# Chunked linear attention and experts on one core: the states' update as four 32x32 squares per chunk in four column blocks

**Profiler page.** How to read it: one execution, slowest core, us unless ns; L and a number is a source line. 1 busy time by engine, 2 the same in 40 slices (tenths; PEclk the granted TensorE clock), 3 DMA queues, 4 the chain that set the end, 5 groups by cost and what they waited for, 6 DMA issues and landing times.

```text
span 2027.8 us, 27700 instructions
## 1 busy us (share of the span) xinstructions
PE 2003.6 (99%) x11048; PEld 1656.6 (82%) x11048; DVE 899.4 (44%) x1792; ACT 550.3 (27%) x986; POOL 723.9 (36%) x600
## 2 busy tenths in 40 slices
PE   7999999999999999999999999999999999999998
PEld 6888888888888888888888888888888888888886
DVE  7777777767752234324333422522342224324311
ACT  6322232223242123123212312411242123123211
POOL 4555544454442224323332431432142214233211
PEclk9999999999999999999999999999999999999999
DMA  7012121202342124214233421521162125224121
GB/s 243 24 64 85 33 74 64 85 28 80 125 148 33 43 58 146 42 59 115 65 67 74 128 45 52 133 62 31 47 155 44 35 47 159 38 63 103 38 32 21
DMA packets 85501, 151.37 MB, mean 75 GB/s; under 512 B 18304, under 2 KB 18304, under 8 KB 85360
## 3 DMA queue, kind: packets, MB, share of 16 engines
q1 hardware_dynamic: 61312, 105.64, 16.2%
q0 software_dynamic: 24048, 43.76, 12.4%
HBM read 109.82 MB, written 39.53 MB: 74 GB/s over the span
## 4 chain that ended last, share of the span: by engine, by line
PE 97%; ACT 1%; issue 1%; DVE 0%; POOL 0%; DMA 0%; POOLq 0%; ACTq 0%
PE bank L1232 49%; PE bank L1496 34%; PE bank L1360 4%; PE bank L1239 2%; PE bank L1551 2%; PE bank L1286 2%; PE bank L1349 1%; PE bank L1327 1%; PE bank L1343 1%; PE bank L1260 1%; PE bank L1320 0%; PE bank L1371 0%; ACT intra_decay L679 0%; DMA out_rows<-x_res 0%; DMA ld_row<-in_L_attn_log_decay 0%
## 5 line engine op out<-in xcount | busy, mean ns | idle before, releaser
L1179 DVE SCALAR_TENSOR_TENSOR h_lo<-bank,h_hi 128x512 fp32r<-128x512 f32 x254 | 175.4, 691 | 749.7 <-ACT h_hi L826 749.4
L618 POOL DMA_INDIRECT gathered<-xn_rows,gather_row x304 | 319.7, 1052 | 478.7 <-DVE x_blocks L1045 294.0
L1232 PE MATMUL bank<-xT_hi,w_hi 128*128 128x512 f32 x1024 | 399.4, 390 | 0.7 <-issue 0.6
L1232 PE MATMUL bank<-xT_hi,w_lo 128*128 128x512 f32 x1024 | 398.7, 389 | 0.0
L1232 PE MATMUL bank<-xT_lo,w_hi 128*128 128x512 f32 x1024 | 398.7, 389 | 0.0
L1496 PE MATMUL bank<-w_hi,h_hi 128*128 128x512 f32 x1016 | 395.7, 389 | 0.3 <-DVE h_lo L1179 0.3
L1496 PE MATMUL bank<-w_hi,h_lo 128*128 128x512 f32 x1016 | 395.8, 390 | 0.0
L1496 PE MATMUL bank<-w_lo,h_hi 128*128 128x512 f32 x1016 | 395.7, 389 | 0.0
L826 ACT ACTIVATE h_hi<-bank 128x512 fp32r<-128x512 f32 x254 | 151.8, 598 | 802.3 <-PE bank L1232 802.2
L631 POOL DMA_INDIRECT out_rows<-y,add_row x80 | 128.9, 1611 | 544.9 <-ACT y L819 473.1
L1232 PEld LDWEIGHTS bank<-xT_hi,w_hi 128*128 128x128 f32 x1024 | 192.2, 188 | 42.3 <-issue 2.5
(11 more groups left out here) (203 smaller groups left out, 2339.3 us busy)
## 6 DMA issues: line engine op xcount, KB each, us to landing
raw_weights<-in_L_ffn_w SPq DMA_DIRECT2D x256, 256.0 KB, 11.5
x_in<-in_L_attn_x SPq DMA_DIRECT2D x32, 256.0 KB, 3.3
xn_rows<-xn SPq DMA_DIRECT2D x32, 256.0 KB, 2.5
x_res<-in_L_attn_x SPq DMA_DIRECT2D x32, 256.0 KB, 4.4
out_rows<-y_attn SPq DMA_DIRECT2D x28, 256.0 KB, 2.0
gathered<-xn_rows,gather_row POOLq DMA_INDIRECT x304
out_rows<-y,add_row POOLq DMA_INDIRECT x80, 5.1
attn_raw<-in_L_attn_Wq SPq DMA_DIRECT2D x4, 256.0 KB, 4.9
```

The costliest lines, as they stand in the source:

```text
L618: pool.indirect_dma_start(xg[:, nth % 2, q * P:(q + 1) * P], None, xn_pieces, bass.IndirectOffsetOnAxis(ap=gather_row[:, col, q:q + 1], ax ...
L1179: v_.scalar_tensor_tensor(lo[:, 0:n * P], h_bank[f % 2][:, 0:n * P], 0.0, hi[:, 0:n * P].bitcast(F32), ALU.max, ALU.subtract).then_inc(S[" ...
L1232: last = mm(dest, at(left[l], t), at_r(right[r], t), start=(i == 0), stop=(i == n - 1))
```

**Starting point.**

- time, median of 3: 2031.12 us (2031.04 to 2031.21)
- the profiled execution's own time: 2029.56 us
- span of that execution in the profile: 2027.8 us
- TensorE busy: 2003.6 us, 99% of the span
- VectorE, ScalarE, GpSimd busy: 44%, 27%, 36%
- granted TensorE clock, mean: 0.998
- first and last start of the update's matmuls (L1327): 40.6 and 534.4 us

**Task.**

```python
def step(S, inp):
    qb, kb, vb = inp
    scores = jnp.einsum('bchd,bshd->bhcs', qb, kb) * D[None]
    o_intra = jnp.einsum('bhcs,bshd->bchd', scores, vb)
    o_inter = jnp.einsum('bchd,bhde->bche', qb, S) * q_decay[None, :, :, None]
    S_new = chunk_decay[None, :, None, None] * S + jnp.einsum('bshd,bshe->bhde', kb * k_decay[None, :, :, None], vb)
    return (S_new, o_intra + o_inter)
```

**Patch.** In the update, each chunk's product of 128x128 is replaced by four products, one for each head of the group. A head's product has the head's 32 columns of keys as weights (128x32), streams the head's 32 columns of values, and writes the head's 32 partitions and 32 columns of the bank. The squares off the diagonal aren't written any more and keep what the turned keys left there, and the mask multiplies them by zero as before. Everything else stays.

```diff
                 pe.wait_ge(S["kd_ready"], u + 1)
                 pe.wait_ge(S["v_ready"], TPG * (g + 1))
                 for c in range(carried_chunks(u)):
-                    last = mm(t_bank[:, c * P:(c + 1) * P], kd[:, c, :], v[:, c, i * P:(i + 1) * P], start=True, stop=True)
+                    for r in range(HPG):
+                        rows = slice(r * HD, (r + 1) * HD)
+                        last = mm(t_bank[rows, c * P + r * HD:c * P + (r + 1) * HD], kd[:, c, rows],
+                                  v[:, c, i * P + r * HD:i * P + (r + 1) * HD], start=True, stop=True)
                 last.then_inc(S["updated"], 1)
```

**Outcome.** About level: a run takes 0.35% less time than it did.

The changed kernel took 2023.48 us (median, 2022.43 to 2024.22) against 2031.03 us (2029.32 to 2031.21), a ratio of 0.9965 with a 95% interval of 0.9956 to 0.9974: faster by 7.5 us between the medians, 0.35% by the ratio. The profiled execution took 2022.43 us, with a span of 2020.7 us against 2027.8 us before. Three lines were added, so the update's line is now L1329, the products with the states L1346, the attention's block products L1352 and the output projection L1363.

The account below looks back on a forecast made before the run. TensorE, busy for 99% of the span, was taken to bound the kernel. The update's 24.9 us would become 26.0 us at 29 ns an instruction, 1.1 us more, giving 2032.2 us, range 2020 to 2036.

Parts of the forecast that it names:

- TensorE's stream bounds the kernel and only the update's cost in it counts: Whole kernel: TensorE is busy for 99% of the span and holds 97% of the chain of waits.
- break-even is 27.8 ns an instruction: States' update: its 24.9 us on TensorE, divided by the change's 896 instructions, gives 27.8 ns each.
- 29 ns the likeliest pace: States' update: each new instruction takes 29 ns with the changes of form, 26.0 us in all.
- the forecast of 1.1 us more: States' update: 26.0 us after the change against 24.9 us before, so 1.1 us more.
- a pace of weight load and matmul pairs: States' update: pairs, not streaming, set the pace; 31.6 ns each as in the attention's products gives 28.3 us, 3.4 us more.
- The smallest products in the trace, 24 ns each: States' update: at the pace of products of 32 columns and fewer, it takes 21.5 us, 3.4 us less.
- changing the form of the array costs a little: Around the update: the array changes form twice more per unit, a cost included in the 29 ns without its own size.
- nothing on TensorE waits for a state: After the update: a key projection of 2.76 us follows before the states are read, so no product waits for them.
- The other side: States' update: blocks start nearly together, rounds take 27 ns, 28 units save 0.52 us each, 2016.5 us; faster by over 0.2%: 0.22.

**Why the prediction was wrong.**

**The main cause.** The kernel became 7.5 us faster mainly because the update's burst (its run of matmuls in TensorE's stream, counted from its first start to that of the full product behind it) fell from 0.81 to 0.39 us for four chunks, and from 0.59 to 0.33 us for three, 10.9 us over 32 units. The change gave part of this back, and by the attention's end 5.1 us were left; 2.0 us more came behind it, in code that the change doesn't touch. Four products in four different column blocks start within 20 ns of each other and run at once, so 32 columns in each of four blocks take 32 ns. All three parts are needed: with the short streams but full 128-column weights the kernel took 2116.3 us, with the blocks but 128-column streams 2037.8 us, and with the same squares made one block after the other 2032.1 us, against 2023.5 us for the change and 2031.0 us before.

**That TensorE's stream bounds the kernel and only the update's cost in it counts.** Right in the main: TensorE is busy for 99% of both spans, and every burst that was made longer made the kernel slower. It isn't the whole: the states' chain counted too, as said below.

**That break-even is 27.8 ns an instruction, and 29 ns the likeliest pace.** The break-even was rightly worked out from 224 instructions in 24.9 us; the pace is the step that failed, and with it the forecast of 1.1 us more. It was 12 ns in a full unit with the tail (0.39 us / 32) and 8 ns without it. The prediction took 31.6 ns from the attention's products, which have the same blocks and weights but stream 128 columns, and read it as a pace of weight load and matmul pairs. It is eight rounds of a 128-column stream. The trace of before showed this, one look deeper than the prediction went. Its group of the attention's block products, in stretches that begin at 333.30 us and end at 333.44, 333.55, 333.66 and 333.77 us:

```profile
L1349 PE MATMUL bank<-scores,v 128*32 128x128 f32 x8 | 0.4, 285 | 0.0
```

```profile
L1349 PE MATMUL bank<-scores,v 128*32 128x128 f32 x12 | 0.5, 280 | 0.0
```

```profile
L1349 PE MATMUL bank<-scores,v 128*32 128x128 f32 x16 | 0.6, 278 | 0.0
```

```profile
L1349 PE MATMUL bank<-scores,v 128*32 128x128 f32 x20 | 0.8, 277 | 0.0
```

Four more have started every 0.11 us. They come in fours 7 ns apart and then wait about 89 ns for the stream to end. A mean of 31.6 ns hides both. A pace limit of pairs would have spread them evenly, and only then could it have been carried over to shorter streams. When the stream was lengthened back to 128 columns the burst was 1.01 us, as in the attention.

The smallest products in the trace, 24 ns each, were the other bound. They are bf16, load 128 columns of weights each and are not in blocks, so they say nothing of 32-column f32 loads in four blocks. The Trainium skill, "TensorE: Matmul & The Clock Gate", section "Back-to-back issue gap", gives about 25 ns as the least from one matmul's start to the next; that holds for the products one block after the other (25 to 32 ns mostly), and doesn't where blocks alternate (7 ns), and there the measurement decides. Its section "The mechanism" lets weight loads overlap matmuls in flight only in other row groups; here all products have the same rows and other columns, and they overlapped: a load and its matmul together took 8 ns, where a load alone is recorded with 113 ns.

**That changing the form of the array costs a little.** The prediction had it in 29 ns as an allowance and gave it no size. It is a fixed price for each burst. Moving half of the squares into a second burst cost 9.7 us for 31 bursts. By the starts it is 0.34 us each: 0.10 us ahead of the first block product, 0.14 us of tail, and 0.11 us until the second full product (10.7 us, of which 1.6 us came back from starts that were no longer late). Of this the old update already paid some behind itself (0.31 us from the first full product to the second, 0.34 us now, where 0.23 us is the pace). The entry shows in the weight loads. In the kernel before, the update's first load starts with the last projection product streaming (0.23 us after the load before it):

```profile
305.58 0.19 PEld L1232 LDWEIGHTS bank<-xnT_hi,wq_lo 128*128 128x128 f32 x1
305.81 1.08 PEld L1327 LDWEIGHTS bank<-v,kd 128*128 128x128 f32 x8
```

In the changed kernel the load port is idle for 0.35 us first, waiting for nothing that the profile shows:

```profile
302.73 0.19 PEld L1232 LDWEIGHTS bank<-xnT_hi,wq_lo 128*128 128x128 f32 x1
303.27 0.35 PEld L1329 LDWEIGHTS bank<-v,kd 128*32 128x32 f32 x32 [0.35 <-issue]
```

This agrees with the Trainium skill, "TensorEngine Tiling (Array Packing)", section "Key Properties", by which a change of tiling mode drains TensorE; its price in this kernel is the 0.34 us.

**That nothing on TensorE waits for a state.** It failed as a step that was true before and not after. In the kernel before, the last step of the states' chain was done 0.2 us or more ahead of the first product that reads them, in each of 32 units. The shorter burst moved the reader forward, but VectorE's chain of masked update and three sums, behind a scaling of heads of 0.68 us, couldn't move as far. In 12 units the reader now starts 0.10 us after the chain's end, late by 0.04 to 0.11 us, and the next product is late by 0.08 us too: 1.6 us in all. With the chain put ahead of the scaling, 11 of the 12 were on time, and the kernel took 2021.8 us.

**The other side.** The prediction named the way in which it came out, rounds of four that take 27 ns, and 0.37 us a unit; 32 ns and 0.39 us were measured. It gave 2016.5 us for it, outside its own range (2020 to 2036 us) and 7 us too fast, since it left out the entry (2.9 us over the units), the late starts (1.6 us) and 0.7 us behind the burst, and counted 28 full units of 0.52 us, 14.6 us, where 16 units save 0.42 us and 16 save 0.26 us, 10.9 us; the 2.0 us from behind the attention work the other way. So the mechanism was at hand and given too small a chance. The time is inside the range, which says little: the centre was 8.7 us off and on the other side of the time before.

**Left open.** In the two profiled executions 2.0 us of the 7.1 us come behind the attention, in code that the change doesn't touch. Five further kernels with as many products in the update, spans from 2019.4 to 2111.7 us, gain 1.4 to 1.9 us in the same part. So it goes with all of them, and not with the length of the burst; whether it comes from the program's form or from the one profiled execution of before isn't shown.

**What to carry to other kernels.**

Products in different column blocks of TensorE overlap only if neighbours in the stream are in different blocks: put the block index in the innermost loop (0.39 us for a burst here, against 0.83 us with it outside), and count a round of four as one stream. Before a mean pace is carried to another size, look at the starts inside the group: fours with a gap between them are bound by the stream, and shrink with it. Then subtract a fixed price for each burst (0.34 us for one more burst here, against 0.42 us won within a burst of 32 instructions), and look at what the next reader waits for, since a shorter burst moves the reader and not its data.

**What the hardware showed that was not expected.**

- 128 columns of f32 weights hold the pace at 109 to 112 ns an instruction whether 128 or 32 columns are streamed (3.49 us for 32). The Trainium skill, "TensorE: Matmul & The Clock Gate", section "LDWEIGHTS (loading the stationary operand)", gives columns / 1.2 ns, by estimate 107 ns for 128 columns, and this agrees; by the same rule 32 columns would be, by estimate, 27 ns, and in alternating blocks a load and its matmul together took 8 ns.
- Block products start 7 ns apart in four different blocks, and for the most part 25 to 32 ns apart within one block.
- A product that waits for its data doesn't only start late: the second product behind it starts 0.18 us after the first instead of 0.11 us, 12 times of 12.
- In the kernel with full weight loads and 32-column streams TensorE's granted clock fell to its level of 1.2 GHz seven times, for 27.3 us in all, each time at the end of a burst of 32 such products or just behind it, at a busy share of 100%. It cost 12.6 us.
